# Factor and offset of the layer norm applied by GpSimd in place of ScalarE, from the second batch on

**Profiler page.** The page is one execution under the profiler, slowest core; times in us unless marked ns, Lnnn a source line. Parts: engine busy times, 40 slices in busy tenths (PEclk is TensorE's granted clock), DMA queues, the critical chain, the costliest instruction groups (busy, mean ns, idle before and its releaser), DMA issues.

```text
span 1748.0 us, 34003 instructions
## 1 busy us (share of the span) xinstructions
PE 1682.2 (96%) x11652; PEld 777.4 (44%) x11652; DVE 1320.4 (76%) x2620; ACT 1220.3 (70%) x2854; POOL 1160.3 (66%) x1154
## 2 busy tenths in 40 slices
PE   8999999999999999999999999999999999999978
PEld 3443444444444444444444444444444444444323
DVE  6888678787678777787777867788677886688772
ACT  4587776776667766678766777657776677676774
POOL 0067666775867667775578855688656776767763
PEclk9999999999999999999999999999999999999989
DMA  7314311343124322243122431224212342122111
GB/s 202 114 38 86 73 44 50 98 91 75 37 62 106 92 50 56 64 104 84 38 74 62 109 78 29 74 74 104 68 44 56 92 86 60 34 62 73 44 50 49
DMA packets 185038, 126.09 MB, mean 72 GB/s; under 512 B 106912, under 2 KB 159264, under 8 KB 184416
## 3 DMA queue, kind: packets, MB, share of 16 engines
q1 hardware_dynamic: 183904, 123.13, 28.0%
q10 hardware_dynamic: 960, 0.79, 0.2%
HBM read 41.50 MB, written 17.05 MB: 33 GB/s over the span
## 4 chain that ended last, share of the span: by engine, by line
PE 76%; ACT 16%; DVE 4%; issue 3%; POOL 1%; ACTq 0%; DMA 0%; SPq 0%; DVEq 0%; POOLq 0%
PE pJ L488 26%; PE pO L692 14%; PE pS L649 10%; PE pT L673 9%; ACT pS L808 6%; PE pT L669 3%; PE pJ L580 3%; ACT PT L796 3%; PE pJ L581 3%; PE pJ L584 3%; PE pS L652 2%; ACT acc L796 2%; DVE mx L1008 1%; PE pT L633 1%; ACT xs L719 1%
## 5 line engine op out<-in xcount | busy, mean ns | idle before, releaser
L1008 DVE TENSOR_REDUCE mx<-pS 128x1 f32<-128x512 f32 (+3 forms) x1216 | 780.2, 656 | 292.3 <-PE pS L649 190.7
L796 ACT ACTIVATE PT<-pT 128x512 f32<-128x512 f32 (+1 forms) x1092 | 637.5, 594 | 413.1 <-PE pT L673 366.9
L1177 POOL TENSOR_TENSOR acc<-acc,PT 128x512 f32<-128x512 f32 x620 | 756.5, 1256 | 37.8 <-PE pO L692 37.8
L673 PE MATMUL pT<-QK 97*128 97x512 f16 (+3 forms) x1280 | 393.0, 318 | 17.6 <-ACT acc L796 10.9
L649 PE MATMUL pS<-QK 96*128 96x512 f16 (+3 forms) x1280 | 391.9, 319 | 16.5 <-ACT pS L808 10.5
L808 ACT ACTIVATE pS<-pS,a 128x384 f32<-128x384 f32 (+3 forms) x512 | 277.0, 547 | 8.3 <-DVE a L1023 8.0
L692 PE MATMUL pO<-PT,V 128*32 128x512 f32 (+3 forms) x2824 | 265.1, 487 | 0.6
L488 PE MATMUL pJ<-xT,wh_q 128*128 128x512 f16 x512 | 192.6, 381 | 1.9 <-ACT xT L737 1.5
L669 PE MATMUL pT<-QK 128*128 128x128 f16 x1024 | 180.9, 220 | 13.1 <-ACT PT L796 10.1
L488 PE MATMUL pJ<-wh_v,xT 128*128 128x512 f16 x512 | 192.1, 378 | 0.8 <-ACT V L776 0.8
L649 PEld LDWEIGHTS pS<-QK 96*128 96x128 f16 x1280 | 124.1, 97 | 154.4 <-ACT pS L808 35.4
(11 more groups left out here) (161 smaller groups left out, 2342.7 us busy)
## 6 DMA issues: line engine op xcount, KB each, us to landing
QK<-sg SPq DMA_DIRECT2D x756, 64.0 KB
xs<-in_x SPq DMA_DIRECT2D x60, 256.0 KB, 3.1
xr<-in_x SPq DMA_DIRECT2D x58, 256.0 KB, 3.1
out<-xr SPq DMA_DIRECT2D x58, 256.0 KB, 2.5
QK<-aT SPq DMA_DIRECT2D x256, 1.0 KB, 1.7
rq<-moved SPq DMA_DIRECT2D x132, 2.0 KB, 1.7
QK<-in_x SPq DMA_DIRECT2D x8, 256.0 KB, 4.4
QK<-in_mqk SPq DMA_DIRECT2D x2, 512.0 KB, 10.1
```

The lines of the kernel that those rows point to most:

```text
L673: ins = e.matmul(slot[:, to:to + 512 - q0], k4[0:97, j, kc], q4[0:97, j, q0:512], start=True, stop=True)
L796: e.activation(probabilities_at(i), t_bank("t", i)[:, 0:cols], ACT.Exp, scale=SS).then_inc(s_p, 1)
L1008: e.tensor_reduce(mx[:, par, part, :].rearrange("p (j q) -> p j q", q=4)[:, heads[0]:heads[-1] + 1, qi], s_bank("s", i)[:, 0:cols].rearran ...
L1177: e.tensor_tensor(a, a, PT[:, RING_AT[i] % NPT, 0:width * len(heads)].rearrange("p (j q) -> p j q", j=len(heads)), ALU.add).then_inc(s_ap, 1)
```

**Timings so far.**

- median of 3 runs: 1748.41 us (1747.96 to 1748.90)
- the profiled execution: 1749.87 us, its span 1748.0 us
- TensorE matmul busy: 1682.2 us (96% of the span)
- VectorE busy: 1320.4 us (76%)
- ScalarE busy: 1220.3 us (70%)
- GpSimd busy: 1160.3 us (66%)
- TensorE busy from 280 to 500 us: 215.64 us of 220
- granted clock from 280 to 500 us: 1.00
- ScalarE and GpSimd busy from 280 to 500 us: 157.30 and 153.59 us of 220

**Reference program.**

```python
def _layernorm(x, axis=-1, eps=1e-05):
    m = jnp.mean(x, axis=axis, keepdims=True)
    v = jnp.var(x, axis=axis, keepdims=True)
    return (x - m) / jnp.sqrt(v + eps)

def _L0_attn_ref(x, Wq, bq, Wk, bk, Wv, bv, Wo, bo):      # H = 16 heads of 32, W = 256
    q, k, v = (proj(W_, b_) for W_, b_ in ((Wq, bq), (Wk, bk), (Wv, bv)))
    scores = jnp.einsum('bhid,bhjd->bhij', q, k) / jnp.sqrt(jnp.asarray(dk, x.dtype))
    im = jnp.arange(L) % W
    scores = jnp.where(im[:, None] >= im[None, :], scores, NEG_INF)
    attn = jnp.einsum('bhij,bhjd->bhid', jax.nn.softmax(scores, axis=-1), v)
    out = attn.transpose(0, 2, 1, 3).reshape(B, L, D)
    return jnp.einsum('bld,ed->ble', out, Wo) + bo

def _L0_ffn_ref(x, weights, scale, bias):
    w = (weights >= 0.0).astype(x.dtype) * 2.0 - 1.0
    y = jnp.einsum('bsi,oi->bso', x, w) * scale + bias
    return jnp.clip(y, -100.0, 100.0)

# x: 8 x 1024 x 512, f32
xn = _layernorm(x)
x = x + _L0_attn_ref(xn, ...) * _silu(_L0_ffn_ref(xn, ...))
```

**Patch.** From the second batch on (56 tiles), GpSimd forms factor times x plus offset with one `tensor_scalar` for each tile, 1.0 apart in nominal time, where ScalarE did it with one activation for each, 0.8 apart. In the first batch the work stays shared as before. Besides, nominal times of products, of the layer norm, of the gates and of some smaller steps are set anew.

```diff
 def wish(kind, a, b):
     if kind == "x" and a == 0:
-        return FIRST + (0.0, 0.11, 1.3, 1.35, 9.0, 9.23, 9.22, 9.3)[b]
+        return FIRST + (0.0, 0.11, 1.3, 1.35, 9.0, 9.23, 9.77, 9.91)[b]
     if kind == "x":
-        return 4 * SL * a + (-97.65, -93.55, -92.31, -87.5, -63.31, -75.95, -58.02, -57.58)[b]
+        return 4 * SL * a + (-97.65, -92.03, -89.81, -87.5, -63.86, -75.95, -58.02, -57.58)[b]
...
     if kind == "qk":
-        return SL * (a - 2) + ((4.3, 15.37, 17.61, 18.51), (5.34, 14.91, 15.83, 22.48), (4.76, 13.8, 14.88, 22.56), (5.13, 12.64, 16.14, 20.67))[a % NG][b]
+        return SL * (a - 2) + ((4.3, 15.37, 17.96, 18.51), (5.55, 14.91, 14.93, 22.48), (4.43, 13.8, 14.88, 24.26), (5.13, 12.64, 16.14, 20.43))[a % NG][b]
...
     if kind == "v":
-        return 4 * SL * a + (-75.68, -66.09, -61.15, -46.54, -45.38, -33.95, -27.33, -16.49)[b]
+        return 4 * SL * a + (-74.54, -66.09, -61.03, -46.54, -45.38, -33.95, -27.33, -16.49)[b]
     if kind == "f" and a == B - 1:
-        return 4 * SL * B + (-99.65, -74.84, -71.47, -63.0, -50.39, -47.49, -37.14, -23.8)[b]
+        return 4 * SL * B + (-99.65, -74.84, -71.47, -63.0, -47.5, -47.49, -37.14, -23.8)[b]
     if kind == "f":
-        return 4 * SL * (a + 1) + (-18.65, -8.82, 1.47, 12.19, 23.24, 24.32, 37.86, 46.91)[b]
+        return 4 * SL * (a + 1) + (-18.65, -8.82, 1.47, 12.27, 23.24, 24.32, 37.86, 46.91)[b]
...
     if kind == "o":
-        return 4 * SL * (a + 1) + (-8.68, -1.88, 8.27, 20.34, 36.36, 39.53, 41.48, 58.21)[b]
-    return 3.85
+        return 4 * SL * (a + 1) + (-8.68, -1.78, 8.27, 22.63, 36.36, 39.35, 43.83, 58.21)[b]
+    return 4.17
...
-LEN = {"x": 0.33, "sm": 0.4, "qk": 3.52, "v": 3.3, "f": 2.46, "o": 3.28, "b": 3.0}
+LEN = {"x": 0.33, "sm": 0.4, "qk": 3.5, "v": 3.3, "f": 2.46, "o": 3.28, "b": 3.0}
...
-    return first + (0, -0.58, 2, 4.84, 5.5)[k] / 5.5 * min(4.74, past_o(i) + 0.3 - first)
+    return first + (0, -0.58, 2, 4.84, 5.5)[k] / 5.5 * min(4.65, past_o(i) + 0.3 - first)
...
-    return (FIRST + (-5.01, -3.3, -2.77, -2.2, 0.5, 0.85, 2.15, 3.08)[i],
+    return (FIRST + (-5.01, -3.47, -2.96, -2.2, 0.27, 0.85, 2.15, 3.08)[i],
             FIRST + (-2.37, -2.1, 2.95, 3.17)[i // 2],
-            FIRST + (-0.53, -0.32, 0.01, 0.14, 4.73, 4.52, 6.43, 5.6)[i])
+            FIRST + (-0.53, -0.32, 0.01, -0.24, 4.73, 4.41, 6.43, 5.6)[i])
...
-        return first, first + 4.56, 0.59, first + 15.16
-    return x0 + -14.94, x0 + -15.33, 0.49, x0 + -5.64
+        return first, first + 4.56, 0.5, first + 15.16
+    return x0 + -16.73, x0 + -13.43, 0.49, x0 + -5.64
...
# ScalarE
-            def layer_norm():
-                for b in range(B):
-                    for t in range(NT):
-                        i = b * NT + t
-                        hb = i // 4
-                        if i < NT and i % 2:
-                            continue
-                        yield at_ln(hb)[3] + 0.8 * (t % 4) if b > 0 else at_ln_first(i)[2]
-                        ln.wait_ge(s_la, 6 + 2 * hb if b > 0 else 2 * (i // 2) + 2)
-                        e.activation(x_tile(i), x_tile(i), ACT.Identity,
-                                     scale=ab[:, hb % 2, 0, t % 4:t % 4 + 1],
-                                     bias=ab[:, hb % 2, 1, t % 4:t % 4 + 1]).then_inc(s_ln, 1)
+            def first_layer_norm():
+                for i in range(0, NT, 2):
+                    yield at_ln_first(i)[2]
+                    ln.wait_ge(s_la, i + 2)
+                    e.activation(x_tile(i), x_tile(i), ACT.Identity, scale=ab[:, i // 4, 0, i % 4:i % 4 + 1],
+                                 bias=ab[:, i // 4, 1, i % 4:i % 4 + 1]).then_inc(s_ln, 1)
...
# GpSimd
+            def normalise_x():
+                for i in range(NT, NTILE):
+                    yield at_ln(i // 4)[3] + 1.0 * (i % 4)
+                    ln.wait_ge(s_la, 6 + 2 * (i // 4))
+                    e.tensor_scalar(x_tile(i), x_tile(i), ab[:, i // 4 % 2, 0, i % 4:i % 4 + 1],
+                                    ab[:, i // 4 % 2, 1, i % 4:i % 4 + 1], ALU.mult, ALU.add).then_inc(s_ln, 1)
...
-            in_time(additions(), first_layer_norm(), layer_norm(), normalise(), gates(), results())
+            in_time(additions(), first_layer_norm(), layer_norm(), normalise_x(), normalise(), gates(), results())
```

More of the change, by code:

```diff
@@ L810, in sum_rows @@
                     ins.then_inc(s_e, 1)
-                yield at_s(ROW_CHUNKS[-1]) + 3.65
+                yield at_s(ROW_CHUNKS[-1]) + 3.82
                 ln.wait_ge(s_mg, 2)
@@ L851, in gates @@
                     e.activation(gate(i), Y[:, :], ACT.Tanh, scale=0.5).then_inc(s_th, 1)
-            in_time(probabilities(), sum_rows(), take_outputs(), split_weights(), layer_norm(), split_x(), take_xt(), stage_qk(), place_first(), store_v(),
+            in_time(probabilities(), sum_rows(), take_outputs(), split_weights(), first_layer_norm(), split_x(), take_xt(), stage_qk(), place_first(), store_v(),
                     high_outputs(), gates())
@@ L1050, in shifts @@
                     e.transpose(aT[:, par, :], a16[:, par, :]).then_inc(s_aT, 1)
-                yield at_s(ROW_CHUNKS[-1]) + 5.45
+                yield at_s(ROW_CHUNKS[-1]) + 6.22
                 ln.wait_ge(s_fx, 1)
@@ L1061, in additions @@
                     n, kb, width, heads = T_TILES[i]
-                    yield at_t(i) + 8.42
+                    yield at_t(i) + 8.11
                     a = acc[:, heads[0]:heads[-1] + 1, 512 - width:512]
@@ L1074, in normalise @@
                 for n in range(NU):
-                    yield past("sm", n) + (-0.45 if n in ROW_AT else 0.04)
+                    yield past("sm", n) + (-0.33 if n in ROW_AT else 0.04)
                     ln.wait_ge(s_on, n)
@@ L1187, in normalise @@
                     e.tensor_tensor(On[n % 2][:, :], On[n % 2][:, :], R[:, :], ALU.mult).then_inc(s_on, 1)
-                    yield past("sm", n) + (3.84 if n in ROW_AT else 4.09)
+                    yield past("sm", n) + (3.84 if n in ROW_AT else 3.57)
                     ln.wait_ge(s_oh, n + 1)
@@ L1291, in move_sums @@
                 for n in ROW:
-                    yield at_s(S_LAST[n]) + (3.78 if n < NU - 1 else 7.0)
+                    yield at_s(S_LAST[n]) + (3.78 if n < NU - 1 else 6.89)
                     par = ROW_AT[n] % 2
@@ L1299, in move_sums @@
                     e.dma_start(moved[par], rS[:, par, 0, :]).then_inc(s_rd[par], 16)
-                    yield at_s(S_LAST[n]) + (3.78 if n < NU - 1 else 7.0) + 3.93
+                    yield at_s(S_LAST[n]) + (3.78 if n < NU - 1 else 6.89) + 3.93
                     ln.wait_ge(s_rd[par], 16 * (ROW_AT[n] // 2 + 1))
```

**Predicted.** The prediction took TensorE to set the pace, so only its waits for ScalarE could be gained: 1748.4 - 6 (relief of ScalarE) + 2 (cost on GpSimd) = 1744.4 us, with a range of 1738 to 1752 us.

**Effect.** New time over old: 0.9961, so close to no change.

The changed kernel takes 1742.41 us (median of 5 runs, 1741.51 to 1743.75), against 1748.90 us for the kernel before beside it: a ratio of 0.9961, 95% interval 0.9950 to 0.9972. It is 6.5 us faster. The forecast was 1744.4 us.

What follows compares the result with a forecast made beforehand.

Steps and rivals of the forecast that it cites:

- Relief of ScalarE: In ScalarE's queue, without the 56 tiles: a quarter of TensorE's about 24 us of waits for ScalarE vanishes, 6 us saved.
- Cost on GpSimd: Tiles push GpSimd's additions back by about 2 us; ScalarE waits longer for probability buffers, putting 2 us on TensorE.
- The new nominal times: no term of their own: On the products: the new times only shift them by fractions of a microsecond, so nothing enters the sum.
- The strongest way to the other side: GpSimd's late additions hold row sums and buffers; each of 14 bursts costs TensorE 0.7 us, about 1755 us; slower: 0.20.

**Why the forecast had the right sign, and which of its terms were off.**

**The outcome and its cause.** The change saves 6.5 us because ScalarE, whose exponentials free TensorE's banks, gets 56 tiles out of its queue, and because the new nominal times suit the queues without these tiles and take most of the cost off GpSimd's longer program. With the tiles left out on both engines and nothing else changed, the kernel took 1743.4 us against 1749.4: the relief is worth 6.0 us. Left out with the new nominal times, it took 1738.5: the times are worth 4.9 us more. With the tiles on GpSimd it takes 1742.4, so they cost 4.0 us. The sum, -6.0 - 4.9 + 4.0 = -6.9 us, is the measured -6.5 us within the runs' spread (the first is taken against 1749.4 us, the second against 1748.9). The order in which the parts are taken matters: the new times with the tiles still on ScalarE cost 3.7 us (1753.1), and from there the relief is worth 14.6 us.

**Luck in the number.** The forecast, 1744.4 us, is 2.0 us from the measured 1742.4 us because two misses have opposite signs: 4.9 us for the new times, put at nothing, and 2.0 us too little for GpSimd.

**Relief of ScalarE, forecast 6 us: right in size with the old times, from the wrong burst.** The forecast took a quarter of TensorE's waits for ScalarE, put at 24 us from the steady stretch (over the whole span the same three waits are 27.1 us). It argued from a burst of four tiles at 449.7 us in which ScalarE has no idle time. That burst gives nothing: TensorE has no listed wait from 446 to 470 us, and leaving out the tiles shifts the starts there by under 0.1 us. The 0.96 us a batch come at the other burst, at 380.9 us in this batch, where ScalarE is busy for all of 20 us. The kernel before by windows (length, busy time of PE, PEld, DVE, ACT and POOL with their instructions, granted clock, DMA share, GB/s):

```profile
380.00:400.00 20.00, 16.60 (x119) 6.53 (x116) 15.07 (x34) 20.00 (x50) 5.56 (x5) 1.00 0.33 76
450.00:470.00 20.00, 20.00 (x129) 9.05 (x123) 13.74 (x23) 13.24 (x24) 18.89 (x16) 1.00 0.24 55
```

So the quarter was a guess that came out, and it holds for the old times only.

**Cost on GpSimd, forecast 2 us through the ring of buffers of the probabilities: too small, and by the wrong path.** It is 4.0 us. ScalarE's waits for GpSimd's additions did grow, from 18.5 to 62.6 us, but with the tiles left out and the new times they are 46.4 us already, and the five whole batches then cost TensorE the same with the tiles as without them (-1.46 and -1.42 us a batch). Most of the cost, 3.3 of the 4.0 us, lies in one place. The first four tiles, at 97 to 104 us, push a stretch of back-to-back additions on GpSimd to 123.83 us, and a 128x16 maximum on VectorE that starts at 118.99 us comes out at 123.86 us, after 4.87 us. GpSimd's timeline of the changed kernel (start, length):

```profile
104.28 19.55 POOL L1178 TENSOR_TENSOR acc<-acc,PT 128x512 f32<-128x512 f32 x16
```

VectorE's:

```profile
118.99 4.87 DVE L1037 TENSOR_TENSOR mx<-mx 128x16 f32<-128x16 f32 x1
```

The same maximum took 1.23 us in the kernel before, where only the last addition was left when it started. In the changed kernel TensorE then stands still for 4.35 us, and from 126 to 133 us its granted clock is 0.66, which means the lower of its levels, 1.2 GHz, for most of it; before the change it was 1.00 there. With only these four tiles put back on ScalarE the changed kernel took 1739.1 us, 3.3 us less. Both the maximum (`mx<-mx`, two parts of `mx`) and the additions (`acc<-acc,PT`) read two operands in SBUF. The Trainium skill, page "SBUF — State Buffer", section "🔬 SBUF: two separate sides", says of such an instruction of VectorE and one of GpSimd: "The shared pair is an **exclusive lock**, not a bandwidth split". The trace agrees that VectorE waits for GpSimd, with 0.03 us between the two ends. The same section gives the pair to the one that starts first for its whole instruction; by that, as an estimate, the maximum would wait for one addition at most, 1.22 us (19.55 / 16). It waited through about four. Where they differ the measurement decides. That the lock is what held it is the page's reading; the runs show the common end and that the wait shrinks with what is left of the additions. The forecast looked for the cost in GpSimd's own results and not in what its busy time does to VectorE.

**"The new nominal times: no term of their own": this step failed.** The forecast held that they only shift products by fractions of a microsecond. They are worth 4.9 us with the tiles left out, and 11.7 us once the tiles are on GpSimd (1754.1 to 1742.4). Put on the kernel before without the move, they cost 3.7 us (1753.1 against 1749.4). So no single value can be put down for them: what they give depends on where the tiles are. A part of why is shown. With the tiles on GpSimd and old times the small steps of the layer norm stand on GpSimd ahead of its last addition, VectorE's additions wait for that, and the row sums on TensorE wait 8.9 us between 280 and 1600 us, up to 1.5 us at once; with the new times of the layer norm, and the products in their old order, that wait is gone and the kernel took 1749.5 us. The new times of the products alone give as much or more (1747.4 us) and leave 6.8 us of that wait, so they gain at other places, which I haven't traced one by one.

**The strongest way to the other side: late additions hold the row sums and the ring, each of the 14 bursts costs TensorE 0.7 us, about 1755 us.** With the tiles moved to GpSimd and every nominal time as before, the kernel took 1754.1 us, but the likeness of the numbers is luck. Fourteen bursts at 0.7 us would be 1758 us and not 1755, and the cost isn't spread over the bursts: 5.3 us of it come from the first one alone, for with that put back on ScalarE the kernel took 1748.8 us. The row sums do wait for late additions, 8.9 us between 280 and 1600 us against 3.2 us before, but there this only cancels the relief: five whole batches take as long as in the kernel before. The forecast didn't see that the new nominal times stood against this cost: they bring it from 10.7 to 4.0 us.

**What stays open.** With the move, one half of the new times (x, layer norm, small steps) saves 4.6 us, the other half (products and gates) 6.7 us, and both 11.7 us, while in five batches of the traces they overlap (1.1 and 1.1 against 1.46 us a batch). Part of the difference lies at the end of the run: after 1647 us the profiled run of the changed kernel gains 2.4 us on the kernel before, and those of the halves lose 1.6 and 1.1 us, with a granted clock of 0.94 against 0.91 from 1600 to 1736 us. Why the clock differs there isn't shown. Another part is that the runs of the move by itself differ. Its profiled run was the fastest of eleven, 5.1 us under the median, with a maximum of 1.06 us and a granted clock of 0.994 over the run; the ten others have 0.989 to 0.991. With the first burst put back all ten runs have 0.992 to 0.994 and spread over 2.9 us instead of 7.3. That fits a long maximum and the slow stretch behind it in the other ten, by a chance whether VectorE gets in between two additions; no trace of such a run was taken. Leaving the tiles out also shortens the way from a tile's load to its use, and no run parts this from the relief of ScalarE.

**What to carry to other kernels.**

When work goes from one engine to another, price the engine that takes it by what its unbroken stretches do to the others, VectorE above all when GpSimd is the one, and look at each place, since one place of 14 can make most of the cost. An order of instructions tuned for one placement of work is a part of the change: here the new order cost 3.7 us with the old placement and gave 11.7 us with the new one. Test both apart, and don't add up what they give. An instruction that ends with another engine's stretch, and takes 30 times its usual time, is the line to look for.

**What the runs showed of the hardware that I had not expected.**

- A 128x16 `tensor_tensor` of VectorE took 0.16 us with GpSimd on small steps (at 376.50 us, with the tiles moved to GpSimd and the old times), 0.91 and 1.23 us beside a 128x512 `tensor_tensor` of GpSimd (at 538.17 us in the changed kernel, at 121.03 us in the kernel before), and 4.87 us when it met a stretch of back-to-back additions of 1.22 us each:

```profile
376.50 0.16 DVE L1037 TENSOR_TENSOR mx<-mx 128x16 f32<-128x16 f32 x1
```

- Whether VectorE gets in between two additions or only behind the last isn't fixed. With the tiles moved and the old times, the same instruction started 14.71 us into the same stretch of 16 additions, as in the changed kernel, and took 1.06 us there instead of 4.87. The two lines of that run:

```profile
104.57 19.55 POOL L1178 TENSOR_TENSOR acc<-acc,PT 128x512 f32<-128x512 f32 x16
...
119.28 1.06 DVE L1037 TENSOR_TENSOR mx<-mx 128x16 f32<-128x16 f32 x1
```

- Factor and offset of a tile took 0.78 us on GpSimd and 0.91 us on ScalarE at the median. GpSimd's longest took 1.74 us, at 102.57 us, while VectorE ran a 128x2048 `tensor_scalar` from 102.27 to 103.67 us.
- A pause of TensorE of 4.35 us was followed by matmuls of 512 columns 0.42 us apart instead of 0.22. The Trainium skill, page "TensorE: Matmul & The Clock Gate", section "Wait — 56ns, not 53.3ns?", has 426.7 and 215.7 ns for the two levels; this trace agrees.
